# Moving the one-hots of a graph kernel's second stage to ScalarE, with three PSUM banks for its pair sums

**Profile.** The page is one execution under the profiler, slowest core; times in us unless marked ns, Lnnn a source line. Parts: engine busy times, 40 slices in busy tenths (PEclk is TensorE's granted clock), DMA queues, the critical chain, the costliest instruction groups (busy, mean ns, idle before and its releaser), DMA issues. The chain is left out here.

```text
span 1713.3 us, 33254 instructions
## 1 busy us (share of the span) xinstructions
PE 1417.1 (83%) x8350; PEld 1001.6 (58%) x8351; DVE 1210.1 (71%) x2456; ACT 698.8 (41%) x1644; POOL 778.6 (45%) x788
## 2 busy tenths in 40 slices
PE   2979999999999999779996999757777777777771
PEld 1447776676767777535555888635555555555550
DVE  5349999999999999833434222357787787778778
ACT  0347777777777777502211122222222212222210
POOL 2026666666666666400001000177666666666630
PEclk9989999999999999989997999858888888898886
DMA  3337676766667676680000243433333333333441
GB/s 121 98 109 190 198 195 192 197 187 195 187 197 191 192 197 189 134 288 1 1 1 0 102 152 132 135 104 97 93 83 82 88 85 86 84 93 82 81 46 60
DMA packets 156186, 211.78 MB, mean 124 GB/s; under 512 B 65444, under 2 KB 116840, under 8 KB 155368
## 3 DMA queue, kind: packets, MB, share of 16 engines
q0 software_dynamic: 45056, 139.90, 30.2%
q1 hardware_dynamic: 107672, 64.97, 13.1%
q10 hardware_dynamic: 3408, 6.29, 1.0%
HBM read 181.66 MB, written 29.43 MB: 123 GB/s over the span
## 5 line engine op out<-in xcount | busy, mean ns | idle before, releaser
L611 POOL DMA_INDIRECT G<-A_table,ixr x352 | 392.1, 1114 | 201.9 <-DVE hb L653 95.3
L1187 POOL DMA_INDIRECT G<-L_table,ixr x352 | 352.8, 1002 | 180.6 <-issue 96.2
L1425 PE MATMUL pw<-G,ohf 128*128 128x264 f32 x704 | 277.5, 496 | 84.7 <-DVE G L1236 62.1
L749 PE MATMUL pz<-w1e,ep 128*128 128x512 f32 x704 | 235.1, 415 | 8.6 <-DVE G L645 7.9
L645 DVE TENSOR_TENSOR G<-pz,G 128x1024 f32<-128x1024 f32 x176 | 215.0, 1222 | 29.5 <-PE pz L751 16.9
L751 PE MATMUL pz<-B,ohT 128*128 x704 | 220.1, 394 | 0.0
L763 PE MATMUL pp<-hb,oh 128*128 128x512 f32 x616 | 174.1, 404 | 31.3 <-DVE hb L653 31.2
L1425 PEld LDWEIGHTS pw<-G,ohf 128*128 128x128 f32 x704 | 130.4, 228 | 117.0 <-issue 61.8
L653 DVE SCALAR_TENSOR_TENSOR hb<-G,hb 128x1024 fp32r<-128x1024 f32 x154 | 188.0, 1221 | 2.0
L708 ACT ACTIVATE hb<-G 128x1024 fp32r<-128x1024 f32 x154 | 161.1, 1046 | 1.7 <-DVE G L645 1.7
L763 PEld LDWEIGHTS pp<-hb,oh 128*128 128x128 f32 x616 | 110.2, 188 | 80.7 <-DVE hb L653 40.0
(11 more groups left out here) (204 smaller groups left out, 1999.7 us busy)
## 6 DMA issues: line engine op xcount, KB each, us to landing
ef<-in_efT SPq DMA_DIRECT2D x178, 128.0 KB, 3.2
L_table<-row SPq DMA_DIRECT2D x20, 1056.0 KB, 4.6
G<-A_table,ixr POOLq DMA_INDIRECT x352, 3.7
G<-L_table,ixr POOLq DMA_INDIRECT x352, 2.8
A_table<-Ab ACTq DMA_DIRECT2D x20, 256.0 KB, 2.0
meta_b<-in_meta SPq DMA_DIRECT2D x184, 4.0 KB
xT<-in_xT SPq DMA_DIRECT2D x1, 2560.0 KB
xTs<-in_xT SPq DMA_DIRECT2D x1, 2560.0 KB, 15.1
```

The costliest lines, as they stand in the source:

```text
L611: pool.indirect_dma_start(G[:, j % GR, :], None, A_dram, bass.IndirectOffsetOnAxis(ap=ixr[:, j:j + 1], axis=0)).then_inc(g_in[j % GR], 16)
L749: mm(z, ep[:, j // CE % 2, j % CE * P:(j % CE + 1) * P], m.w1e[:, w, :], start=(w == 0), stop=False)
L1187: pool.indirect_dma_start(G[:, b, j, :], None, T_dram, bass.IndirectOffsetOnAxis(ap=ixr[:, b, j:j + 1], axis=0)).then_inc(g_in[b][j], 16)
L1425: last = mm(pw[:, j // 2 % 2, 0:ROW], ohf[:, 1 - b, j, :], G[:, 1 - b, j, :], start=(j % 2 == 0), stop=(j % 2 == 1))
```

**Starting point.**

- time, median of 3 (lowest to highest): 1716.08 us (1711.8 to 1719.99)
- profiled execution: own time, span of its trace: 1715.47 us, 1713.3 us
- PE (TensorE) busy: 1417.1 us, 83% of the span
- DVE (VectorE) busy: 1210.1 us, 71%
- ACT (ScalarE) busy: 698.8 us, 41%
- POOL (GpSimd) busy: 778.6 us, 45%
- 40 to 700 us, the first stage: PE, DVE, ACT busy of 660 us: 616.16, 571.41, 482.73 us
- 980 to 1690 us, mostly the second stage: PE, DVE, ACT, POOL busy of 710 us: 543.26, 476.46, 159.39, 358.16 us

**Reference program.**

```python
h_all = jnp.einsum('nf,rof->rno', x, W).reshape(r, n, h, d)
h_src = h_all[edge_type, src]
h_dst = h_all[edge_type, dst]
scores = jnp.einsum('ehd,hd->eh', h_src, attn_src) + jnp.einsum('ehd,hd->eh', h_dst, attn_dst)
scores = jnp.where(scores > 0, scores, NEG_SLOPE * scores)
amax = jnp.maximum(jax.ops.segment_max(scores, dst, num_segments=n), 0.0)
w = jnp.exp(scores - amax[dst])
denom = jax.ops.segment_sum(w, dst, num_segments=n) + 1e-12
w = w / denom[dst]
out = jax.ops.segment_sum(h_src * w[..., None], dst, num_segments=n)
```

**Modification.** In the second stage the one-hots leave VectorE. ScalarE makes them as the first stage does: the distance |iota - target| for each step (16 a group), then relu(1 - distance) for four steps at once. Two small broadcasts (targets, tile boundaries) go to ScalarE too. TensorE turns a step's one-hot three steps later in the pass rather than one. The pair sums get three PSUM banks in place of two, and VectorE adds a pair's sum two pairs after it was asked for; the last such addition stands behind the subtraction that leads to the weights. The turned scores and targets go into the bank of the maxima. Target scores are laid out head by type, so that the reduction over types reads neighbouring elements. In the first stage the two buffers of turned one-hots get a PSUM bank each.

```diff
-            pt = psum(ctx, "pt", [P, 2, 2, P])
+            pt = psum(ctx, "pt", [P, 2, 4, P])
...
-                    do(dve.tensor_copy(wtd[:, 0, :].rearrange("p (r h) -> p r h", r=R), v[:, 0, :, H:2 * H]))
+                    do(dve.tensor_copy(wtd[:, 0, :].rearrange("p (h r) -> p r h", r=R), v[:, 0, :, H:2 * H]))
...
+            away = sb(ctx, "away1", [P, 2, 4, P])
-            pq = psum(ctx, "pq", [P, 4, P])
-            pw = psum(ctx, "pw", [P, 2, 512])
+            pw = psum(ctx, "pw", [P, 3, 512])
...
-                            dve.tensor_scalar(oh[:, 1 - b, j, :], iota_b[:, :], m.dl[:, bass.ds((n + 1) * GU + j, 1)], None,
-                                              ALU.is_equal).then_inc(s["one_hots"], 1)
...
-                            dve.tensor_tensor(a, a, pw[:, j // 2 % 2, 0:ROW], ALU.add).then_inc(s["accumulated"], 1)
+                            dve.tensor_tensor(a, a, pw[:, j // 2 % 3, 0:ROW], ALU.add).then_inc(s["accumulated"], 1)
...
-                                                     sd8[:, js, :].rearrange("p u (r h) -> p u h r", r=R), AX.X, ALU.add))
+                                                     sd8[:, js, :].rearrange("p u (h r) -> p u h r", r=R), AX.X, ALU.add))
...
-                            if nxt:
-                                one_hot(j)
-                            if prev and j and j % 2 == 0:
-                                accumulate(j - 2)
+                            if prev and j >= 4 and j % 2 == 0:
+                                accumulate(j - 4)
...
                         if prev:
-                            accumulate(GU - 2)
+                            accumulate(GU - 4)
                         if now:
                             dve.wait_ge(s["edge_max"], n + 1)
                             dve.tensor_tensor(w8[:, 0, :], sc[:, 0, :], pm[:, 2, :], ALU.subtract).then_inc(s["less_max"], 1)
+                        if prev:
+                            accumulate(GU - 2)
...
+                        def distances(k):
+                            for i in range(4):
+                                last = nc.scalar.activation(away[:, k % 2, i, :], m.iota[:, :], ACT.Abs, scale=-1.0,
+                                                            bias=m.dl[:, bass.ds((n + 1) * GU + 4 * k + i, 1)])
+                            last.then_inc(s["distances"], 1)
+
+                        def one_hots(k):
...
+                            act.wait_ge(s["distances"], (n + 1) * 4 + k + 1)
+                            nc.scalar.activation(oh[:, 1 - b, 4 * k:4 * k + 4, :], away[:, k % 2, :, :], ACT.Relu, scale=-1.0,
+                                                 bias=m.ones[:, 0:1]).then_inc(s["one_hots"], 1)
...
                         if now:
                             turned(1, n, b)
-                            for k in range(4):
...
+                        if nxt:
+                            distances(0)
+                        for k in range(2):
+                            if now:
                                 widen(k)
-                            copy(dT[:, :], pq[:, 1, :], s["scores_turned"], s["targets_copied"])
+                            if nxt:
+                                one_hots(k)
+                                distances(k + 1)
+                        if now:
+                            copy(dT[:, :], pm[:, 3, :], s["scores_turned"], s["targets_copied"])
+                            widen(2)
+                        if nxt:
+                            one_hots(2)
+                        if now:
                             copy(rl[:, 0, :], pm[:, 0, :], s["step_max_turned"], s["step_max_0"])
+                        if nxt:
+                            distances(3)
+                        if now:
                             copy(rl[:, 1, :], rlf[:, :], s["step_max_rest"], s["step_max_1"])
                         if nxt:
+                            one_hots(3)
                             turned(0, n + 1, 1 - b)
...
                         for j in range(GU):
-                            if nxt and j:
-                                turn(j - 1)
+                            if nxt and j >= 3:
+                                turn(j - 3)
```

More of the change, by code:

```diff
@@ L697, in copy_turned @@
                         wait_pair(act, z_made, it, k, ago=4)
-                        nc.scalar.activation(ohT[:, at:at + 2, :], pt[:, k % 2, :, :], ACT.Copy,
+                        nc.scalar.activation(ohT[:, at:at + 2, :], pt[:, k % 2, 0:2, :], ACT.Copy,
                                              accum_out=m.degs[:, bass.ds(it * U + 2 * k, 1)]).then_inc(ohT_made, 1)
@@ L1039, in _ @@
                     do(dve.tensor_copy(wt[:, :, :].rearrange("p f (r h w) -> p f r h w", r=R, h=H)[:, 1, :, :, HD], v[:, 1, :, 0:H]))
-                    do(dve.tensor_copy(wtd[:, 0, :].rearrange("p (r h) -> p r h", r=R), v[:, 0, :, H:2 * H]))
-                    do(dve.tensor_copy(wtd[:, 1, :].rearrange("p (r h) -> p r h", r=R), v[:, 1, :, H:2 * H]))
+                    do(dve.tensor_copy(wtd[:, 0, :].rearrange("p (h r) -> p r h", r=R), v[:, 0, :, H:2 * H]))
+                    do(dve.tensor_copy(wtd[:, 1, :].rearrange("p (h r) -> p r h", r=R), v[:, 1, :, H:2 * H]))
                     dve.sem_inc(v_copied, 1)
@@ L1125, in gnn_kernel @@
             w8 = sb(ctx, "w8", [P, 2, GU * H])
-            iota_b = sb(ctx, "iota_b", [P, P], BF16)
             ident_b = sb(ctx, "ident_b", [P, P], BF16)
+            away = sb(ctx, "away1", [P, 2, 4, P])
             pt = ctx.enter_context(nc.psum_tensor("pt1", [P, 2, 8, P], BF16))
             psd = psum(ctx, "psd", [P, GU, R * H])
-            pq = psum(ctx, "pq", [P, 4, P])
             pm = psum(ctx, "pm", [P, 4, GU * H])
-            pw = psum(ctx, "pw", [P, 2, 512])
+            pw = psum(ctx, "pw", [P, 3, 512])
             s = {k: sem(ctx, "s_" + k) for k in (
-                "gate_1",
+                "gate_1", "distances", "targets_spread", "cont_spread",
                 "indices_copied", "one_hots", "one_hots_wide", "one_hots_turned", "turned_copied",
@@ L1201, in _ @@
                     regs = [dve.alloc_register(f"nt_w{j}") for j in range(GU)]
-                    dve.tensor_copy(iota_b[:, :], m.iota[:, :]).then_inc(s["dve_steps"], 1)
                     dve.tensor_copy(ident_b[:, :], m.ident[:, :]).then_inc(set1, 1)
@@ L1206, in _ @@
                     dve.memset(fw[:, :, :, :], 0.0).then_inc(s["dve_steps"], 1)
-                    dve.wait_ge(s["dve_steps"], 4)
-                    K = 10
+                    dve.wait_ge(s["dve_steps"], 3)
+                    K = 8
                     def body(n, b, u, prev, now, nxt):
-                        c = [4]
+                        c = [3]
                         def do(ins):
@@ L1258, in target_scores @@
                                 dve.wait_ge(s["types_scores"], n * 2 + k + 1)
[L1259 to L1262, removed]
+                                dve.tensor_tensor(sd8[:, js, :].rearrange("p u (h r) -> p u h r", r=R),
+                                                  psd[:, js, :].rearrange("p u (h r) -> p u h r", r=R),
+                                                  m.emask[:, bass.ds(n * GU + js.start, GU // 2), :].unsqueeze(2).to_broadcast(
+                                                      [P, GU // 2, H, R]), ALU.mult).then_inc(s["types_masked"], 1)
                             else:
@@ L1273, in scores @@
                                                  raw[:, 0, :].rearrange("p (u h) -> p u h", u=GU), ALU.add))
[L1274 to L1277, removed]
+                            dve.scalar_tensor_tensor(sc[:, 0, :], raw[:, 1, :], 0.2, raw[:, 1, :], ALU.mult, ALU.max
+                                                     ).then_inc(s["scores"], 1)
                         def step_max():
@@ L1282, in step_max @@
                             do(dve.tensor_tensor(eq[:, 1:P], dT[:, 1:P], dT[:, 0:P - 1], ALU.is_equal))
-                            do(dve.tensor_tensor_scan(run[:, 0, :], eq[:, 0:P], pq[:, 0, :], 0.0, ALU.mult, ALU.max))
+                            do(dve.tensor_tensor_scan(run[:, 0, :], eq[:, 0:P], pm[:, 1, :], 0.0, ALU.mult, ALU.max))
                             dve.scalar_tensor_tensor(run[:, 1, :], eq[:, 1:P + 1], 0.0, run[:, 0, :], ALU.is_equal, ALU.mult
@@ L1289, in node_max @@
                             cv = cb[:, 0:H * (GU + 1)]
-                            do(dve.tensor_scalar(cv.rearrange("p (h u) -> p h u", h=H)[:, :, 1:GU + 1],
-                                                 m.cont[:, bass.ds(n * GU, GU)].unsqueeze(1).to_broadcast([P, H, GU]), 0.0, None,
-                                                 ALU.add))
+                            dve.wait_ge(s["cont_spread"], n + 1)
                             dve.tensor_copy(mb[:, :, 0:1], fw[:, 1 - b, :, GU:GU + 1])
@@ L1345, in body @@
                             dve.tensor_tensor(w8[:, 0, :], sc[:, 0, :], pm[:, 2, :], ALU.subtract).then_inc(s["less_max"], 1)
```

(45 more changed lines are left out.)

**Estimate beforehand.** The prediction took the second stage to be bound by a loop through VectorE's queue, no engine being full. Of 6 us removed some 2.6 us a group remain, 22 x 2.6 = 57 us, less 4: about 53 us, so 1663 us, between 1632 and 1700.

**Outcome.** Run time went down by 1.6%.

The changed kernel takes 1688.10 us (median of 4, 1686.65 to 1688.68), before it was 1715.64 us (median of 4 on the same footing): ratio 0.9837, 95% interval 0.9813 to 0.9862, so 27.5 us less. The profiled execution took 1688.68 us, its trace spans 1686.7 us.

A forecast was written before the change was run, and what follows sets the result against it.

The forecast's parts named there:

- The pass is a loop through VectorE's queue, so work or a wait that goes from it lies on the path: Second stage: no engine is full; VectorE hands values to TensorE and ScalarE and back, so whatever leaves its queue counts.
- The period of 26.1 us: Second stage: time taken by each of the 22 groups, read between two score additions.
- the limits: Second stage: GpSimd needs 1.28 us a gather, 20.4 us for 16; TensorE must finish a group's sums before the last maxima.
- Up to 6 us a group removed from VectorE: Second stage, at best: one-hots perhaps 3 us, pair-sum waits 2.5 us (most of it), reduction over neighbours 0.8 us a group.
- Some 2.6 us a group remain: Second stage: what is left of the 6 us after limits and ScalarE's cost; 22 x 2.6 = 57 us.
- the next limit: Second stage: TensorE, which must finish a group's sums before the last maxima, limits the gain next; no size given.
- 1 us a group for ScalarE's longer queue: Second stage: copies carrying the maxima stand behind distances in ScalarE's in-order queue, a cost of 1 us a group.
- 4 us once for the first group's one-hots: Start of the second stage: one-hots made before anything overlaps cost about 4 us once.
- The first stage's second bank counted as nothing: First stage: the second bank for the turned one-hots was taken to change the time by nothing.

**Why the prediction was right in its direction and twice too large.**

**The main cause of the measured outcome.** The kernel got faster because the 16 one-hots of a group left VectorE's queue, which lay on the loop of the passes: with them back on VectorE (and turned by TensorE one step later, as before) and all else of the change kept, it took 1704.64 us rather than 1688.10, so 16.5 us of the 27.5 hang on them. Of the other parts two were undone, one at a time, and neither is worth anything on top: with the pair sums put back into two banks it took 1685.45 us, with the old layout of the target scores 1689.28. The remaining 11 to 12.5 us appear while VectorE still makes the one-hots (1704.64 us against 1717.12 for the kernel before in the same batch); which of the other parts brings them there was not separated.

The gain stopped at 1.3 us a group because TensorE, at half clock for much of each pass, did not follow. VectorE's busy time fell by 3.54 us a group, but its idle time grew by 2.24, as it now waits for TensorE's target scores and last maxima. TensorE is busy 18.86 us of a group before and 19.04 after; 7.5 us of a group went by at its lower clock before and 9.5 after. That the clock holds the passes is shown by adding seven matmuls a group, which nobody reads, where TensorE waits: on the kernel with two banks they took the granted clock between 1200 and 1550 us from 0.79 to 1.00 and the time from 1685.45 to 1662.18 us. Most of that brake had been there before the change; the growth of 2.0 us is worth at most 1.0 us a group by an estimate (half the clock loses half of 2.0 us), and TensorE's busy time grew by 0.18 us only. How much of the shortfall the growth made is not shown, as the kernel before was not run with the added matmuls.

**Forecast 1663 us, 53 us less; measured 1688, 27.5 us less.** The time lies inside the range of 1632 to 1700, which was wide, and faster was given 0.85. By terms:

- *The pass is a loop through VectorE's queue, so work or a wait that goes from it lies on the path.* Right for the work: moving the one-hots off a queue that was busy 71% of the span shortened the passes. Wrong for the wait: that for the pair sums fell by 46.6 us between 1110 and 1640 us, and with the pair sums put back the kernel was no slower.
- *The period of 26.1 us.* Read from a single pair of groups; over all 22 the mean was 24.96 us. It is not in the sum, but it put the limits (20.4 us a group for GpSimd's 16 gathers among them) further away than they were.
- *Up to 6 us a group removed from VectorE.* The pieces are there: 3.54 us a group of busy time and 2.2 us of waits for pair sums, (50.6 - 4.0) / 21. As terms of a sum for the kernel's time they were wrong: two of the three, the pair sums and the layout, could each be undone with a loss of at most 1.2 us, since VectorE then waited for TensorE at another place.
- *"Some 2.6 us a group remain."* This step failed; 1.3 us remained. The number has no working: the prediction named TensorE as the next limit but put no price on it. The trace before had one: TensorE busy 18.86 of 24.96 us, and a stretch at half clock in which the matmul of a step takes 1.24 us rather than 0.66. The time that was missing reappears as VectorE's waits for target scores (6.4 to 59.3 us) and for the last maxima (15.6 to 53.6 us). That the clock holds the passes, and not the hand-overs between the engines whatever the clock, is shown by the seven matmuls added where TensorE waits (23.3 us less at clock 1.00); moving target scores behind the last maxima in TensorE's queue brought nothing like it (1685.83 us, at 0.78). Why the share at half clock grew with the change was not taken apart.
- *1 us a group for ScalarE's longer queue.* Too much as far as the distances go: without them the kernel took 1678.21 us, 0.45 us a group less by the median and 0.23 to 0.27 in the two executions at the changed kernel's clock. The four relus a group were not taken out.
- *4 us once for the first group's one-hots.* Nearly nothing: the first subtraction of maxima comes 37.5 us after the table stage's last ScalarE copy (1142.04 - 1104.52), before 37.2 us (1139.73 - 1102.54). There was room for the new work: VectorE had waited 8.2 us for the first gathered rows, and waits 3.5 us now.
- *The first stage's second bank counted as nothing.* Right: 596.7 us from that stage's first to its last distance, before 595.8.

The Trainium skill, "TensorE: Matmul & The Clock Gate", section "What's actually happening", says that "the default state is throttled, and activity releases the throttle." The traces agree: with the seven matmuls added, a group's 9.9 us at half clock (42% of 23.50 us) went to none between 1200 and 1550 us. The Trainium skill, "TensorE: Matmul & The Clock Gate", section "HAM oscillation", tells of a kernel that falls back to half clock in each round of its loop; in this one, by slices of 1 us, the clock fell in every pass from the second on.

**What to carry to other kernels.**

In a loop that hands values around several engines, taking work off one engine is worth at most what the next one can follow; before counting on a gain, read how long the other engines are busy in one pass and at which granted clock TensorE runs there. A wait that disappears proves nothing until the part is undone by itself: here a 47 us smaller wait was worth no time. Where TensorE waits at half clock behind narrow matmuls, a few wide ones in the waiting time, in a bank that no one reads, can pay: here 23.3 us.

**What the runs showed of the hardware that was not expected.**

- Seven added matmuls of 256 f32 columns a group made the kernel with two banks 23.3 us faster (1685.45 to 1662.18 us), and the clock from 1200 to 1550 us went from 0.79 to 1.00.
- A distance on ScalarE has a record of 390 ns, but four of them take 1.26 us, about 0.29 us from one start to the next: (1.26 - 0.39) / 3. Sixteen cost 5.0 us, not the 6.2 that their records add up to. From the timeline of after:

```profile
1355.00 1.26 ACT L1362 ACTIVATE away<-iota,dl 128x128 f32<-128x128 f32 x4
```

- The reduction of 128x512 f32 takes 683 ns over neighbours and 1065 to 1074 ns with a stride of 8 elements. The Trainium skill, "SBUF — State Buffer", section "Door 1: The DMA port swizzle", says that consecutive accesses run at full rate as long as they stay in the same 16-byte line; a stride of 32 bytes never does, and the two durations agree with that.
